# A graph network in four layers: later starts for GpSimd's scatter of edge counts and for its gathers in layers 2 and 3

## The chip, the cores and the metric

The kernel runs on one core of one Trainium2 chip. The metric is device time of one execution, in microseconds. The core has five engines that run their own queues in order and meet only at semaphores: TensorE (PE, matmuls and transposes), VectorE (DVE), ScalarE (ACT), GpSimd (POOL), and SyncE (SP, which issues DMAs).

## The reference, cut to what matters

3125 nodes with 256 features, 50,000 edges sorted by destination. Four stages, each followed by a residual and a layer norm:

```python
# stage 0: weighted sum of neighbours, then a dense layer
neigh = segment_sum(edge_weight[:, None] * x[src], dst);  out = x @ w_self + neigh @ w_neigh + bias
# stage 1: attention over edges with 8 heads and edge features
alpha = leaky(a_src.h[src] + a_dst.h[dst] + sum(relu(edge_attr @ We) * h[dst]))
out = segment_sum(h[src] * softmax_by_dst(alpha), dst) + bias
# stage 2: a GCN layer (with 1/sqrt(degree)), then two GAT layers, 4 heads each,
#          each with batch norm and relu or elu
e = leaky(alpha_s[src] + alpha_d[dst]);  out = segment_sum(softmax_by_dst(e) * h[src], dst) + b
# stage 3: three GIN layers: two dense layers with batch norm on (h + segment_sum(h[src], dst))
```

## The kernel before, in words

Nodes lie in 25 tiles of 128 rows. Edges lie in 416 steps of up to 128 edges whose destinations fall into one node tile; a step's edges are the partitions. Sixteen steps are a round, and four steps are a quad. The order of the work is written out by hand for each engine, and semaphores join it. In time:

1. **Stage 0, edges.** 104 quads of four steps. POOL adds each step's message rows into tables in HBM by an indirect DMA (`l0_scatter`, L599 to L607, 416 of them). DVE also counts, beside it, how many edges share a pair of nodes (`counts`).
2. **Stage 0, nodes** (`first_layer_nodes` on PE, DVE and ACT): products for x, for the summed neighbours and for stage 1, unrolled tile by tile. At the same time POOL runs `adjacency()` (L621 to L629): 391 indirect DMAs that scatter the counts, 128 numbers of two bytes each, into the matrix `t_adj` in HBM. At most eight are in flight. The matrix is first read by the GCN layer, and later by the three GIN layers.
3. **Look-up 0** (`look_up(0, 8)` on PE, `edge_scores` on DVE, `encoded` on ACT, `score_rows` on SP): a loop of 26 rounds that finds every edge's score by matmuls with one-hot matrices. DVE adds one to the semaphore `sc_dv` as each quad is done (L1913, and L1893 in look-ups 1 and 2). The semaphore begins at 2, and look-up k ends at 2 + 104(k + 1).
4. **Softmax 0**, on DVE, PE and ACT.
5. **Sum 0** (`add_up(0)`): for each step a gathered tile of 128 rows is weighed (DVE, L2039), multiplied by a one-hot matrix (PE, L981), and added to its node tile (DVE, L2053). The rows come from POOL's `gathers(0)` (L640 to L677): one indirect DMA for each step, L651, in groups of four, with two groups in flight, into a ring of 96 steps. The first 64 steps' buffers are free early. The next ones are in use by look-up 0, and `looked_up()` (L661) waits for its end.
6. The GCN layer, a multiplication with `t_adj`.
7. **Look-up 1, softmax 1, sum 1.** Its gathers (`gathers_x`, L679 to L692) start as soon as `table1` is in HBM, and the ring holds 192 steps.
8. **Look-up 2, softmax 2, sum 2**, with `gathers(2)` and a ring of 96 steps, started as soon as `table2` is in HBM.
9. Three GIN layers, bound by PE's matmuls, and the last norm.

POOL's program is at L694 to L703: `adjacency()`, a wait for all its scatters, a memset (L697) that DVE waits for ahead of sum 0, then `gathers(0)`, the masks of the GCN layer, `gathers_x()`, `gathers(2)`. It is one queue in order. In look-ups 1 and 2 the loop takes two rounds in one pass.

Of the kernel before, what the change touches and what calls it, by code (L numbers as in the profile page):

```python
# [13 lines left out]
S = ET + NT - 1  # L14
SB, SQ = 4, 104
UN, HU = 16, 8
# [30 lines left out]
QU = 4  # L47
# [21 lines left out]
def build(nc, a):  # L69

    with ExitStack() as ctx:
# [31 lines left out]
        def place(g, i, h):  # L103

            return h + (3, 0, 6)[g] if i is LAPS[g] else h
# [224 lines left out]
        def done(name):  # L330

            if name not in stage:
                stage[name] = (sem("s_" + name), 0)
            return stage[name][0]

        def count(name, n):

            return done(name), stage[name][1] + n
# [8 lines left out]
        def written(j):  # L347

            u = j % (2 * NACC)
            return (moved + gath)[u], 16 * (L0K if u < NACC else 0) + 16 * (j // (2 * NACC) + 1)  # L350

        def landed(g, i, c):

            return gath[c % NACC], counts_at[NACC + c % NACC] + 16 * GU * (S // (NACC * GU) * g + RG[g] // (NACC * GU) * i + c // NACC + 1)
# [228 lines left out]
        @block.gpsimd  # L583
        def _(pool):
            pool.memset(prev_i, -1).then_inc(done("carry_set"), 1)
            pool.memset(flat_a[:, 6400:6400 + D], 0.0).then_inc(done("zeroed"), 1)
            pool.iota(iota[:, :], [[1, CW]], 0, 0, allow_small_or_imprecise_dtypes=True).then_inc(done("iota"), 1)
            pool.iota(iota_p[:, :], [[0, 1]], 0, 1, allow_small_or_imprecise_dtypes=True).then_inc(done("iota"), 1)
            pool.memset(ones[:, :], 1.0).then_inc(done("iota"), 1)
            pool.memset(flat_a[:, 5376:6400], 0.0).then_inc(done("zeroed"), 1)  # L590

            pool.wait_ge(*count("te", 1))
            for to, source, landing in ((key_i, a["dst2"], "key_rows"), (srow_i, a["src2"], "src_rows"), (ew_g, a["ew2"], "ew_rows"), (attr_g, a["attr"], "attr_rows")):
                for b in range(SB):
                    pool.indirect_dma_start(to[:, b, :], None, source, bass.IndirectOffsetOnAxis(ap=te_i[:, b:b + 1], axis=0)).then_inc(done(landing), 16)

            pool.sem_inc(done("hot_s"), UN // QU)

            def l0_scatter(k, q, first=False):  # L599
                pool.wait_ge(*count("l0_evac", k + 3))  # L600
                pool.wait_ge(*count("l0_sidx", k + 1))
                for u in range(L0H):
                    if not first:
                        pool.wait_ge(moved[u], 16 * k)
                    pool.sem_inc(done("l0_prev" if u == L0H - 1 else "pool_go"), 1)
                    pool.indirect_dma_start(t_neigh[u], bass.IndirectOffsetOnAxis(ap=idx_b[:, q * L0H + u:q * L0H + u + 1], axis=0),  # L606
                                            msg[:, q * L0H + u, :], None, compute_op=ALU.add).then_inc(moved[u], 16)  # L607

            pool.sem_inc(done("l0_prev"), 3)
            pool.wait_ge(*count("zero_tab", 16 * NACC))  # L610
            l0_scatter(0, 0, first=True)
            with pool.Fori(0, L0IT - 1) as i:
                for q in range(1, L0N + 1):
                    l0_scatter(L0N * i + q, q % L0N)
            for q in range(1, L0N):
                l0_scatter(L0N * (L0IT - 1) + q, q)
            for u in range(L0H):
                pool.wait_ge(moved[u], 16 * L0K)
            pool.sem_inc(done("l0_scat_all"), 1)

            def adjacency():  # L621

                pool.wait_ge(*count("adj_zero", 16 * CLEAR * NG))
                pool.wait_ge(*count("counts", 1))
                for j in range(EDGES_T):
                    if j >= 2 * NACC:
                        pool.wait_ge(*written(j - 2 * NACC))
                    pool.indirect_dma_start(t_adj, bass.IndirectOffsetOnAxis(ap=adj_x[:, j:j + 1], axis=0), counts[:, j:j + 1],  # L628
                                            None).then_inc((moved + gath)[j % (2 * NACC)], 16)  # L629

            def carry_ends(name, ready):

                pool.wait_ge(*ready)
                for i, n in enumerate(SEQ):
                    if i >= 2:
                        pool.wait_ge(*count("agg_mm_" + name, i - 1))
                    pool.sem_inc(done("pool_go"), 1)
                    pool.tensor_scalar(ends_at[0:EQ, i % 2, :], iota[0:EQ, :], carry_d[:, n:n + 1], None, ALU.is_equal).then_inc(done("ends_" + name), 1)  # L638

            def gathers(g, tab, w, ready, n):  # L640

                def four(i, c, first=False):

                    if c >= 2:
                        pool.wait_ge(*landed(g, i, c - 2))
                    elif not first:
                        pool.wait_ge(*landed(g, i - 1, RS // GU + c - 2))
                    pool.sem_inc(done("pool_go"), 1)
                    at = place(g, i, c // 2)
                    for u in range(c % 2 * GU, c % 2 * GU + GU):  # L650
                        pool.indirect_dma_start(around[g][at][:, u, 0:w], None, tab, bass.IndirectOffsetOnAxis(ap=idx_a[:, at * HU + u:at * HU + u + 1], axis=0)  # L651
                                                ).then_inc(gath[c % NACC], 16)

                def into(i, h, first=False):

                    pool.wait_ge(idx_ready, (S // HU) * g + (RS // HU) * i + h + 1)
                    pool.sem_inc(done("pool_go"), 1)
                    four(i, 2 * h, first)
                    four(i, 2 * h + 1, first)

                def looked_up():  # L661

                    for h in range(2):
                        pool.wait_ge(hot_kept[h], 16 * (S // QU // 2) + 16)
                    pool.wait_ge(*count("sc_dv", 2 + S // QU))

                pool.wait_ge(*count(ready, n))
                pool.wait_ge(*count("kept", 16 * min(g + 1, 2)))
                for h in range(RS // HU):
                    if g == 0 and h == 8:  # L670
                        looked_up()
                    into(0, h, first=(g == 0 and h == 0))
                with pool.Fori(1, LAPS[g]) as i:
                    for h in range(RS // HU):
                        into(i, h)
                for h in range(LEFT[g]):
                    into(LAPS[g], h)  # L677

            def gathers_x():  # L679

                pool.wait_ge(*count("table1", 16))
                pool.wait_ge(*count("kept", 32))
                for n in range(S // HU):
                    if n >= RG[1] // HU:
                        pool.wait_ge(msg_ready, S + HU * n - RG[1] + HU)
                    for c in (2 * n, 2 * n + 1):
                        if c >= 2:
                            pool.wait_ge(*landed(1, 0, c - 2))
                        pool.sem_inc(done("pool_go"), 1)
                        for u in range(c % 2 * GU, c % 2 * GU + GU):  # L690
                            pool.indirect_dma_start(x_rows[n % (RG[1] // HU)][:, u, :], None, table[1],  # L691
                                                    bass.IndirectOffsetOnAxis(ap=src_x[:, n * HU + u:n * HU + u + 1], axis=0)).then_inc(gath[c % NACC], 16)  # L692

            adjacency()  # L694
            for u in range(2 * NACC):
                pool.wait_ge((moved + gath)[u], counts_at[u])
            pool.memset(early_sb[:, :].rearrange("p (u w) -> p u w", w=GW)[:, :, D + 8:D + 9], 1.0).then_inc(done("early_one"), 1)  # L697
            gathers(0, table[0], D, "table0", 16)
            carry_ends("gcn", (step_mm, RS + S))
            gathers_x()  # L700
            gathers(2, table[2], D, "table2", 16)
            for l in range(3):
                carry_ends(f"gin{l}", (step_mm, RS + 3 * S) if l == 0 else count(f"agg_mm_gin{l - 1}", NC))  # L703
# [1651 lines left out]
```

## Time and profile before

| | |
|---|---|
| device time, median of 3 runs | 4290.07 us (4288.07 to 4296.16) |
| span of the profiled execution | 5597.1 us |
| the profiled execution's own time beside its span | the page gives none |
| PE busy | 3296.1 us, 59% of the span |
| DVE busy | 2608.5 us, 47% |
| POOL busy | 2329.1 us, 42% |
| ACT busy | 1784.1 us, 32% |
| HBM traffic | 404.03 MB read, 141.04 MB written |

A span is the time from the first to the last instruction. Busy shares are averages over stages with different limits. Here the span is well above the median of the runs, so the table's microseconds belong to the recorded execution. POOL's busy time is that of building descriptors for its DMAs, not of moving data. "issue" names idle time in which an engine waited for nothing that the profile shows, and "remote" an event whose source it doesn't know.

### The profile page before, as it was taken

The page shows a single profiled execution, that of the slowest core. Times are in us where ns is not written, and L with a number is a line of the kernel's source. Part 1 is how long each engine was busy: PE and PEld are TensorE (multiplying, and loading weights), DVE is VectorE, ACT ScalarE, POOL GpSimd, SP SyncE. Part 2 cuts the span into 40 slices and gives each one's busy share as a digit, 9 for nine tenths or more (in the row PEclk, how much of TensorE's full clock was granted, in tenths as well). Part 3 has the DMA queues.
Part 4 walks back from the last instruction along what each step waited for, and adds up shares of the span by engine and source line. Part 5 has one row for each costly group of instructions (what it writes and reads, how often), then busy time and mean ns, then how long its engine had stood idle before and what let it go on. Part 6 is the DMA issues. An engine that isn't in the chain of part 4 may idle for free. (4 is left out here: it accounts for less than half of the span.)

```text
span 5597.1 us, 67496 instructions
## 1 busy us (share of the span) xinstructions
PE 3296.1 (59%) x16088; PEld 2121.1 (38%) x16089; DVE 2608.5 (47%) x6268; ACT 1784.1 (32%) x3811; POOL 2329.1 (42%) x2110
## 2 busy tenths in 40 slices
PE   5566663111459965446702655671745565999998
PEld 4444442100337742223701522340623333444454
DVE  7666772010249884447201744680654458021213
ACT  3444441000349953334200133460033346020212
POOL 5777887777230046662174065306046640000000
PEclk7887886555679977667755866895866676999999
DMA  8988885100245532232512500004622231313131
GB/s 223 182 181 177 151 138 127 51 22 0 78 121 149 148 97 86 84 88 91 184 33 63 145 22 21 12 14 131 189 61 86 86 112 60 104 61 104 60 106 40
DMA packets 413937, 543.83 MB, mean 97 GB/s; under 512 B 139432, under 2 KB 303361, under 8 KB 413363
## 3 DMA queue, kind: packets, MB, share of 16 engines
q1 hardware_dynamic: 250806, 305.92, 19.5%
q0 software_dynamic: 126368, 178.93, 15.5%
q10 hardware_dynamic: 36573, 56.91, 2.9%
q8 instruction: 62, 1.02, 0.1%
q14 instruction: 128, 1.05, 0.1%
HBM read 404.03 MB, written 141.04 MB: 97 GB/s over the span
## 5 line engine op out<-in xcount | busy, mean ns | idle before, releaser
L981 PE MATMUL ps<-shared_sb,onehot 128*128 128x264 f32 (+1 forms) x1600 | 597.6, 491 | 381.2 <-issue 238.1
L2053 DVE TENSOR_TENSOR accum<-accum,ps 128x264 f32 (+1 forms) x1248 | 530.8, 425 | 528.1 <-issue 341.8
L606 POOL DMA_INDIRECT t_neigh<-resid_sb,idx_b x416 | 655.9, 1577 | 217.8 <-issue 99.5
L1289 ACT ACTIVATE onehot<-iota,drel 128x128 f32<-128x128 f32 x1248 | 381.7, 388 | 1057.2 <-PE ps L904 697.3
L1040 PE MATMUL ps<-score_sb,shared_sb 128*128 128x512 f16 (+1 forms) x3150 | 641.7, 364 | 17.8 <-DVE shared_sb L2082 17.7
L651 POOL DMA_INDIRECT score_sb<-table,idx_a x192 | 200.1, 1042 | 920.4 <-issue 459.6
L981 PEld LDWEIGHTS ps<-shared_sb,onehot 128*128 128x128 f32 x1600 | 315.2, 229 | 664.5 <-issue 596.7
L771 PE MATMUL ps<-score_sb,onehot 128*128 x832 | 299.8, 523 | 330.7 <-DVE onehot L1737 323.0
L651 POOL DMA_INDIRECT shared_sb<-table,idx_a x384 | 363.0, 945 | 240.1 <-ACT idx_a L1272 129.5
L628 POOL DMA_INDIRECT t_adj<-counts,early_sb x391 | 410.0, 1049 | 122.0 <-issue 122.0
L638 POOL TENSOR_SCALAR onehot<-iota,carry_d 98x512 bf16<-98x512 f32 x28 | 43.6, 1562 | 976.8 <-PE ps L1057 814.0
L1040 PEld LDWEIGHTS ps<-score_sb,shared_sb 128*128 128x128 bf16 x3150 | 309.1, 99 | 339.1 <-issue 11.4
L691 POOL DMA_INDIRECT resid_sb<-table,src_x x224 | 212.3, 948 | 360.2 <-DVE shared_sb L2039 243.0
L771 PEld LDWEIGHTS ps<-score_sb,onehot 128*128 128x128 f32 x832 | 205.2, 258 | 408.3 <-issue 371.5
L881 PE MATMUL ps<-not_lo,lo_hot 128*128 128x400 bf16 x416 | 135.9, 367 | 306.1 <-DVE score_sb L1886 151.5
L1886 DVE TENSOR_REDUCE score_sb<-ps 128x400 f32 x208 | 119.6, 575 | 337.2 <-remote 263.1
L651 POOL DMA_INDIRECT resid_sb<-table,idx_a x192 | 181.5, 945 | 191.9 <-DMA t_resid<-resid_sb 92.4
L2119 DVE TENSOR_TENSOR resid_sb<-resid_sb,ps 128x256 f32<-128x256 f32 x50 | 20.7, 421 | 504.9 <-remote 397.7
L2039 DVE TENSOR_TENSOR shared_sb<-shared_sb,ps 128x256 f32<-128x256 f32 x512 | 212.8, 416 | 84.2 <-issue 60.0
L902 PE MATMUL ps<-score_sb,onehot 128*128 x832 | 226.1, 416 | 39.8 <-DVE score_sb L1908 23.9
L2291 DVE TENSOR_TENSOR accum<-accum,ps 128x1024 f32<-128x1024 f32 (+1 forms) x21 | 23.2, 1107 | 484.2 <-PE ps L1057 483.9
L1187 ACT ACTIVATE resid_sb<-ps 128x1024 f32<-128x1024 f32 x104 | 106.4, 1023 | 436.1 <-PE ps L780 243.1
(390 smaller groups left out, 6578.7 us busy)
## 6 DMA issues: line engine op xcount, KB each, us to landing
score_sb<-t_adj SPq DMA_DIRECT2D x105, 640.0 KB, 3.9
accum<-t_hot SPq DMA_DIRECT2D x208, 256.0 KB
accum<-t_drel SPq DMA_DIRECT2D x208, 128.0 KB
shared_sb<-t_key SPq DMA_DIRECT2D x104, 256.0 KB
t_hot<-shared_sb SPq DMA_DIRECT2D x104, 256.0 KB
t_adj<-accum ACTq DMA_DIRECT2D x70, 320.0 KB
shared_sb<-t_adj SPq DMA_DIRECT2D x35, 640.0 KB, 9.3
t_neigh<-accum ACTq DMA_DIRECT2D x4, 3328.0 KB
```

Source lines behind the costliest of these rows:

```text
L606: pool.indirect_dma_start(t_neigh[u], bass.IndirectOffsetOnAxis(ap=idx_b[:, q * L0H + u:q * L0H + u + 1], axis=0), msg[:, q * L0H + u, :], ...
L628: pool.indirect_dma_start(t_adj, bass.IndirectOffsetOnAxis(ap=adj_x[:, j:j + 1], axis=0), counts[:, j:j + 1], None).then_inc((moved + gath ...
L651: pool.indirect_dma_start(around[g][at][:, u, 0:w], None, tab, bass.IndirectOffsetOnAxis(ap=idx_a[:, at * HU + u:at * HU + u + 1], axis=0) ...
L691: pool.indirect_dma_start(x_rows[n % (RG[1] // HU)][:, u, :], None, table[1], bass.IndirectOffsetOnAxis(ap=src_x[:, n * HU + u:n * HU + u ...
L771: mm = pe.matmul(ps[:, 2 * h + u // 2, (u % 2) * D:(u % 2) * D + D], hot_t0[:, h, u * P:(u + 1) * P], hrows[:, bass.ds(at[u], 1), 0:D], st ...
L881: pe.matmul(ps[:, b if k == 0 else q % 2, 0:n_to * NT * H], lo_hot[:, q, :], not_lo[:, to, :].unsqueeze(2).to_broadcast([P, n_to, H, NT]), ...
L902: mm = pe.matmul(ps[:, 4 + j, 0:GW], hot, hrows[:, bass.ds(at[q * QU + j], 1), :], start=True, stop=True)
L981: pe.matmul(ps[:, RING[(HU * h + u) % len(RING)], 0:w], onehot[:, h % 2 * HU + u, :], around[g][place(g, i, h)][:, u, 0:w], start=True, st ...
L1040: mm = pe.matmul(ps[:, 2 * (i % 3) + f, 0:w], h_gin[:, t, m, f * P:(f + 1) * P], ring["gin"][:, at % HOLD, c, 0:w], start=(t == 0 and m == ...
L1289: last = act.activation(onehot[:, h % 2 * HU + u, :], iota[:, 0:P], ACT.Abs, bias=drel[:, bass.ds(step + u, 1)], scale=-1.0)
L2039: dve.tensor_tensor(v, of_src, now_w[:, u, 0:H].unsqueeze(2).to_broadcast([P, H, D // H]), ALU.mult).then_inc(msg_ready, 1)
L2053: dve.tensor_tensor(to, to, bank.unsqueeze(1), ALU.add).then_inc(step_acc, 1)
```

## The change

POOL gets three more waits, each on `sc_dv`. The scatter of counts starts when twelve quads of look-up 0 are done (three rounds of sixteen steps). The gathers of sum 1 start when sixteen quads of look-up 1 are done, and those of sum 2 when sixteen quads of look-up 2 are (two passes of their loop). Nothing else changes, and no order within POOL's queue does.

```diff
+            def looking_up(k, n):
+
+                pool.wait_ge(*count("sc_dv", 2 + S // QU * k + n))
+
             def adjacency():
 
+                looking_up(0, 3 * UN // QU)
                 pool.wait_ge(*count("adj_zero", 16 * CLEAR * NG))
                 pool.wait_ge(*count("counts", 1))
...
                 pool.wait_ge(*count(ready, n))
                 pool.wait_ge(*count("kept", 16 * min(g + 1, 2)))
+                if g > 0:
+                    looking_up(g, 16)
                 for h in range(RS // HU):
...
                 pool.wait_ge(*count("table1", 16))
                 pool.wait_ge(*count("kept", 32))
+                looking_up(1, 16)
                 for n in range(S // HU):
```

## Rows read from the trace of the kernel before

**Rows 1.** The page: its span, and busy time by engine.
```profile
span 5597.1 us, 67496 instructions
PE 3296.1 (59%) x16088; PEld 2121.1 (38%) x16089; DVE 2608.5 (47%) x6268; ACT 1784.1 (32%) x3811; POOL 2329.1 (42%) x2110
```
**Rows 2.** Windows: stretch, length, busy us (count) by engine, clock, DMA share, GB/s.
```profile
905.00:1440.00 535.00, 92.38 (x230) 59.61 (x230) 56.53 (x98) 18.15 (x44) 411.51 (x392) 0.53 0.13 32
1440.00:1523.00 83.00, 45.23 (x186) 35.59 (x187) 21.06 (x53) 32.41 (x83) 0.11 (x1) 0.71 0.28 85
```
**Rows 3.** Source view of L628, the scatter: ns min/median/max, first and last start.
```profile
L628 POOL DMA_INDIRECT t_adj<-counts,early_sb x391: 954/959/7867, 909.9 to 1437.7; - x196
```
**Rows 4.** Timeline: start, us, engine, line, operation, count, idle before and its releaser.
```profile
978.27 0.42 DVE L2119 TENSOR_TENSOR resid_sb<-resid_sb,ps 128x256 f32<-128x256 f32 x1 [10.78 <-issue]
978.75 2.07 PE L802 MATMUL ps<-weights,shared_sb 128*128 128x256 f32 x4 [9.13 <-issue]
979.98 0.96 POOL L628 DMA_INDIRECT t_adj<-counts,early_sb  x1 [0.30 <-issue]
981.25 0.95 POOL L628 DMA_INDIRECT t_adj<-counts,early_sb  x1 [0.30 <-issue]
989.47 0.42 DVE L2119 TENSOR_TENSOR resid_sb<-resid_sb,ps 128x256 f32<-128x256 f32 x1 [10.78 <-remote]
```
**Rows 5.** Windows of L1913 alone, one for each quad of look-up 0.
```profile
1540.00:1620.00 80.00, 3.78 (x3) 0.55 0.41 118
1640.00:2000.00 360.00, 115.75 (x90) 1.00 0.59 148
```
**Rows 6.** Windows of L1889 alone, one for each quad of look-ups 1, 2.
```profile
2785.00:3045.00 260.00, 1.55 (x6) 0.50 0.13 31
3045.00:3185.00 140.00, 23.53 (x94) 0.90 0.67 188
3785.00:3925.00 140.00, 2.22 (x9) 0.52 0.38 114
```
**Rows 7.** Source view of L2053, the add of sums 0, 1 and 2.
```profile
L2053 DVE TENSOR_TENSOR accum<-accum,ps x416: 423/426/434, 2077.0 to 2632.7; 128x265 f32 x139
L2053 DVE TENSOR_TENSOR accum<-accum,ps x416: 422/423/431, 3221.6 to 3708.4; 128x264 f32 x139
L2053 DVE TENSOR_TENSOR accum<-accum,ps x416: 422/423/431, 4097.4 to 4653.8; 128x264 f32 x139
```
**Rows 8.** Timeline of PE in sum 1, after POOL's last gather.
```profile
3583.22 5.38 PE L981 MATMUL ps<-shared_sb,onehot 128*128 128x264 f32 x16 [0.35 <-DVE accum L2053]
3588.95 5.38 PE L981 MATMUL ps<-shared_sb,onehot 128*128 128x264 f32 x16 [0.35 <-DVE accum L2053]
```
**Rows 9.** Timeline of POOL in softmax 0 and at the start of sum 0.
```profile
2019.38 3.62 POOL L651 DMA_INDIRECT score_sb<-table,idx_a  x1 [405.69 <-issue]
2023.30 0.94 POOL L651 DMA_INDIRECT score_sb<-table,idx_a  x1 [0.31 <-issue]
2024.55 0.95 POOL L651 DMA_INDIRECT score_sb<-table,idx_a  x1 [0.30 <-issue]
...
2048.14 7.04 POOL L651 DMA_INDIRECT score_sb<-table,idx_a  x1 [0.30 <-issue]
...
2081.06 0.94 POOL L651 DMA_INDIRECT resid_sb<-table,idx_a  x1 [3.38 <-ACT idx_a L1272]
```
**Rows 10.** Source view of L1889 in look-up 1.
```profile
L1889 DVE TENSOR_REDUCE score_sb<-ps x104: 247/248/259, 2778.2 to 3186.9; 128x96 f32 x104
```
**Rows 11.** Timeline of POOL after its last scatter of counts.
```profile
1440.17 0.11 POOL L697 MEMSET early_sb<- 128x8 f32 x1 [1.39 <-DMA t_adj<-counts,early_sb]
```
**Rows 12.** Timeline in look-up 0: a reduction on DVE and a gather beside it.
```profile
1533.68 1.29 DVE L1913 TENSOR_REDUCE score_sb<-score_sb 128x1088 f32 x1 [0.23 <-issue]
1534.00 0.96 POOL L651 DMA_INDIRECT resid_sb<-table,idx_a  x1 [0.30 <-issue]
```
**Rows 13.** Timeline of PE in sum 0: one step beside POOL's gathers.
```profile
2172.44 1.22 PE L981 MATMUL ps<-score_sb,onehot 128*128 128x265 f32 x2 [2.97 <-issue]
```
**Rows 14.** DMA queues: kind, packets, MB, share of 16 engines.
```profile
q8 instruction: 62, 1.02, 0.1%
q14 instruction: 128, 1.05, 0.1%
```

## The prediction

> **What bounds the kernel now.** I began with the page: 5597.1 us of span, no engine above 59% busy [rows 1]. The page gives no other time of its execution, and the runs had a median of 4290.07 us, 1307 us below this span. Durations below come from the recorded execution; I must first say what of it the runs can contain.
>
> The windows view cuts the span by stage [rows 2]. PE, DVE and ACT are nearly idle for 535 us (905 to 1440) while POOL is busy 411 us with the scatter of counts, although the node products of layer 0 are waiting to be done. The source view of L628 gives 391 scatters [rows 3], one every 1.26 us [rows 4]. Beside them the timeline shows four matmuls and one DVE add every 11.2 us, though the products wait only for the add four before them; POOL never falters. Counting quads (four steps) in the look-ups gives the same picture [rows 5, 6]: look-up 0 does 90 quads in 360 us alone (4.0 us each), but 3 in 80 us beside gathers; look-up 1 does 94 in 140 us alone (1.49 us each), but 6 in 260 us while gathers run and just after; look-up 2 does 9 in 140 us so. I call this the crawl.
>
> Is the crawl in the runs? I add up what would go without it.
> - Nodes: 905 to 1523 is 618 us. The part without POOL took 83 us. The other 535 us hold 92 us of PE work, partly beside 57 us on DVE [rows 2], and 8 us in which PE waits for the first biased rows; free, I put them at 108 us (an estimate). So 191 us free, 427 saved.
> - Look-ups: 80 us for 3 quads (12), 260 us for 6 (9), 140 us for 9 (13): 446 saved.
> - The three sums over edges take 555.7, 486.8 and 556.4 us from first to last add [rows 7]. Alone, eight steps take 5.73 us, 0.72 us a step [rows 8], while a gather takes 1.25 us (0.95 and 0.30 between) [rows 9]. With 96 gathers in hand at the start, POOL has 320 more: 4 + 320 x 1.25 + 8 = 412 us, for sums 0 and 2. Sum 1 has its gathers from the start of look-up 1 on, 192 of them ahead: it ends 416 x 1.25 + 8 = 528 us after that start and begins 189 us after it (155 for 104 quads; 34 from the last quad at 3186.9 [rows 10] to the first add at 3221.6), so 339 us. Saved 144 + 148 + 144 = 436.
>
> 427 + 446 + 436 = 1309, and 5597 - 1309 = 4288 us beside a median of 4290. So I take the runs to have no crawl, and POOL at its recorded pace. Then POOL's DMAs bound sums 0, 1 and 2, and what counts is how early POOL starts.
>
> **The change part by part.** Three waits on POOL, each of nothing but a semaphore; no DMA, instruction or byte goes away. POOL is in order, so behind each wait stand all later scatters and gathers.
>
> First wait: `adjacency()`, free at 905 now, waits for 12 quads of look-up 0. Let L be the end of look-up 0 (2018 here) and a the spacing of POOL's DMAs.
> - Look-up 0 alone takes 104 x 4.0 = 416 us; twelve quads are done at L - 416 + 48 = L - 368.
> - 391 scatters at 1.26: 494 us, end at L + 126. Before, scatters and 64 gathers (494 + 80 = 574 us) began some 191 us ahead of look-up 0 and lay under nodes and look-up (191 + 416 = 607 us): all hidden. That cover is gone.
> - Waiting for the last landings and the memset behind them, then the first gather: 4 us (the memset starts 1.39 us after POOL's last scatter [rows 11]).
> - 416 gathers at 1.25: 520 us, none early now. The last starts at L + 650; landing, weighing, product and add 10 us: L + 660.
> - DVE holds POOL up in the softmax that follows look-up 0 [rows 9]: 9 of 32 gathers took longer than 1 us where 0.95 is usual, one 3.62 and two 7.0, 18 us too much in all. Before, it fell into slack (the 96 were in hand by 2077); now it is on the path: L + 678.
> - Before: the first gather beyond the 96 at 2081.06, so L + 63, and 320 x 1.25 + 10: L + 473.
> The sum ends 205 us later. In general it is 487a - 405 with scatters at a + 0.01: a = 1.25 gives 204, and a = 0.95, were the 0.30 between them the recording's alone, 58. I take 205, the spacing of the rows, which the account above bears out; both ends stay for the range. The matmul loop needs 0.72 us a step, so it follows the gathers, and only late. SP and DVE wait for these semaphores no earlier than in that sum (DVE for the memset, SP ahead of the residual's return).
>
> Freeing the nodes from the scatter: nothing in the runs by the account above; below nothing it can't cost, above it the third rival has the price.
>
> Second wait: gathers of sum 1 start 16 quads into look-up 1, 16 x 1.49 = 24 us later. They end at 24 + 520 + 8 = 552 us instead of 528; the loop alone would at 189 + 298 + 8 = 495. Price 24 us; at a = 0.95 it is nothing (403 + 24 is under 495).
>
> Third wait: of sum 2, 24 us too. Only 96 gathers fit ahead: 120 us, done 144 us into a look-up and softmax of 189. Nothing; were there less than 144 us of cover, it would cost the difference.
>
> Sum: 205 + 24 = 229 us; 4290 + 229 = 4519, and I say 4515.
>
> One rule speaks for more. The rows first: a gather that started at 1534.00, during DVE's reduction of 1533.68 to 1534.97, took 0.96 us [rows 12], and the long ones above stood beside scans and SCALAR_TENSOR_TENSOR. The Trainium skill (SBUF — State Buffer, the "DVE blocks DMA" trap) says that a DMA issued from GpSimd waits for its descriptors while DVE holds the shared port with a two-port operation. If L1913 were one, some of 104 x 1.29 = 134 us would lie on the 391 scatters, now wholly beside look-up 0, and the time would go to as much as 4653; by the row it doesn't.
>
> **The rivals.**
> - A smaller loss. POOL faster when nothing is recorded: at a = 0.95, 58 + 0, so 4348 us. Or sum 0 runs slower than 0.72 us a step because PE, half idle, stays at the lower of its two clocks: beside gathers one step's two matmuls took 1.22 us [rows 13], where a batch of sixteen alone took 5.38 [rows 8]. Then both versions need 508 us for the sum and only the start moves, from L + 59 to L + 140: 81 + 24, so 4395. Against it: the account closes with 412.
> - No difference. It needs 200 us from somewhere else to cancel, so only a mixture of the first rival and the next.
> - Faster: the crawl is partly real, and afflicts only straight code and loops just entered. For it: each crawl seen in a look-up was in its first two rounds, quads 3 to 9 or so, so that the trace can't say how a loop in full swing bears POOL's DMAs; that is just where the waits are put. If a = 0.95, POOL gives back 416 x 0.3 = 125 in the first stage (with 0.30 between its scatters too), and 96 + 33 + 96 = 225 in the sums, and 350 us of real crawl fit into 4290. All of it removed, less 58: 3998. More likely the look-up then crawls in the nodes' place (494 us of scatters are merely moved), and if 150 of them come back, less 58, the time is about 4198. Against it: the account closes without it; the loop of sum 0, in full swing, stands still beside gathers as well (2.97 us ahead of one step [rows 13]); and the crawl is even, not in bursts. A rule that would make it real is in the Trainium skill (Runtime: NRT & Kernel Launch, Instruction fetch mechanics): engines fetch their code by DMA in blocks of 16 KiB. The two instruction queues moved 190 packets in the whole span [rows 14], far too few for a stall at each of some 40 products.
> - The change doesn't do what it says: excluded, the semaphore of look-up 0 can't reach 14 before its twelfth quad.
>
> **How the numbers follow.** Full loss (4450 to 4550) 0.62; smaller loss (4340 to 4450) 0.14; no difference 0.08; faster 0.16, about 4198. By 0.2% of 4290 (9 us, what a measurement can tell): slower 0.76, same 0.08, faster 0.16. The range 4280 to 4550 leaves out the faster case and a loss beyond the rows.
>
> **What would show it.** In the profile after: nodes done some 190 us after 905 and L628's first start near 1145; POOL without a gap from there to the last gather of sum 0, if the crawl doesn't stretch look-up 0 again. The recorded span can't settle the time: there the crawl is only moved (191 + 48 + 494 us, and 73 quads of 292, and 68 for the 64 gathers: 1093 us against 1113), so I expect it to stay within some 50 us of 5597 while the runs grow by 225. The prediction is wrong if the runs get no longer; the failed step is then that the runs have no crawl, or that POOL bounds sum 0.

## The result and the profile after

The changed kernel takes 4475.02 us (median of 4 runs, 4471.44 to 4480.86), the kernel before 4290.94 us (median of 4, 4288.07 to 4296.16): ratio 1.0427, interval 1.0412 to 1.0442, 184 us slower. The forecast was 4515 us, range 4280 to 4550.

The page of the changed kernel:

```profile
span 4471.7 us, 67497 instructions
PE 3248.9 (73%) x16088; PEld 2087.4 (47%) x16089; DVE 2593.2 (58%) x6268; ACT 1791.5 (40%) x3811; POOL 2298.1 (51%) x2110
```

Here span and median agree, which they did not in the record shown ahead of the prediction [rows 1]. So the kernel before was recorded a second time, unchanged (the first experiment below). That record has a span of 4283.9 us beside runs of 4285 us, and all comparisons that follow are against it; I call it "before, recorded again". Nothing in that record, or in the changed kernel's, crawls beside POOL's DMAs. This is its timeline in the nodes, at the place of [rows 4]: start, duration, engine, line, operation, count, idle before and its releaser.

```profile
966.23 1.41 DVE L2119 TENSOR_TENSOR resid_sb<-resid_sb,ps 128x256 f32<-128x256 f32 x4
966.79 1.10 PE L802 MATMUL ps<-weights,accum 128*128 128x256 f32 x4 [2.90 <-DVE resid_sb L2119]
```

The gap between such groups is 3 us here, where [rows 4] had 9 to 11. The stages, in windows (length, busy us and count of PE, PEld, DVE, ACT and POOL, clock, DMA share, GB/s). First before, recorded again: nodes, then look-up 0.

```profile
905.00:1038.00 133.00, 96.21 (x428) 79.36 (x428) 75.42 (x150) 49.59 (x128) 104.61 (x94) 0.83 0.61 178
1038.00:1485.00 447.00, 403.14 (x2663) 311.30 (x2661) 371.38 (x464) 381.92 (x416) 333.10 (x349) 0.99 0.72 153
```

The same of the changed kernel:

```profile
910.00:1042.00 132.00, 95.04 (x428) 79.12 (x428) 76.28 (x151) 50.26 (x128) 0.00 (x0) 0.82 0.60 180
1042.00:1496.00 454.00, 400.25 (x2663) 309.33 (x2661) 372.07 (x464) 382.56 (x415) 307.08 (x321) 0.99 0.68 136
```

In the nodes POOL has gone from 105 busy us to none, and the stage takes 132 us instead of 133. Taking the scatter away from the nodes gives them a microsecond.

Now the lines that the sum was made of, in the changed kernel: the scatter of counts and what POOL waited for ahead of it, the quads of look-up 0, and the adds of sums 0, 1 and 2 (source views, as [rows 3, 7]; L633 was L628, L1921 was L1913, L2061 was L2053).

```profile
L633 POOL DMA_INDIRECT t_adj<-counts,early_sb x391: 952/958/7041, 1089.3 to 1602.2; - x196
  DVE score_sb L1921: 182.6, 1
L1921 DVE TENSOR_REDUCE score_sb<-score_sb x104: 1285/1286/1290, 1042.1 to 1495.7; 128x1088 f32 x104
L2061 DVE TENSOR_TENSOR accum<-accum,ps x416: 422/425/434, 1622.4 to 2136.3; 128x265 f32 x139
L2061 DVE TENSOR_TENSOR accum<-accum,ps x416: 419/421/431, 2469.2 to 2843.4; 128x264 f32 x139
L2061 DVE TENSOR_TENSOR accum<-accum,ps x416: 417/421/430, 3113.3 to 3529.1; 128x264 f32 x139
```

The same of before, recorded again:

```profile
L628 POOL DMA_INDIRECT t_adj<-counts,early_sb x391: 957/962/7873, 904.0 to 1412.8; - x196
L1913 DVE TENSOR_REDUCE score_sb<-score_sb x104: 1285/1286/1289, 1038.1 to 1484.7; 128x1088 f32 x104
L2053 DVE TENSOR_TENSOR accum<-accum,ps x416: 422/425/433, 1544.2 to 1973.2; 128x265 f32 x139
L2053 DVE TENSOR_TENSOR accum<-accum,ps x416: 418/422/431, 2305.0 to 2656.0; 128x264 f32 x139
L2053 DVE TENSOR_TENSOR accum<-accum,ps x416: 418/421/430, 2925.8 to 3342.1; 128x264 f32 x139
```

In that kernel POOL's 65th gather of sum 0, the first into a buffer that look-up 0 uses, starts 22.7 us after the last quad:

```profile
1507.40 1.93 POOL L651 DMA_INDIRECT score_sb<-table,idx_a  x1 [0.30 <-issue]
```

It waited for nothing ("issue", 0.30): POOL came to it so late. The look-up didn't hold POOL up here.

Now read the last starts of the adds. The first scatter starts 185.3 us later (1089.3 against 904.0), and sum 0 ends 163.1 us later (2136.3 against 1973.2), sum 1 187.4 us later, sum 2 187.0, the kernel 187.8. So between these two records the first wait costs 163, the second 24, the third nothing, and all of it is there by the end of sum 1. (Some 6 us of the 163 were there before any of the waits: in the changed kernel's record stage 0's last scatter starts at 905.2, in the other at 899.2. The runs of the first wait alone, below, give 157.)

POOL's own timeline in the changed kernel (columns as above): first scatter, the scatters that took long in softmax 0, and the passage to the gathers.

```profile
1089.30 0.99 POOL L633 DMA_INDIRECT t_adj<-counts,early_sb  x1 [182.59 <-DVE score_sb L1921]
1090.60 0.96 POOL L633 DMA_INDIRECT t_adj<-counts,early_sb  x1 [0.31 <-issue]
...
1497.96 3.65 POOL L633 DMA_INDIRECT t_adj<-counts,early_sb  x1 [0.30 <-issue]
1513.27 1.90 POOL L633 DMA_INDIRECT t_adj<-counts,early_sb  x1 [0.30 <-issue]
...
1535.49 7.04 POOL L633 DMA_INDIRECT t_adj<-counts,early_sb  x1 [0.30 <-issue]
...
1602.17 0.95 POOL L633 DMA_INDIRECT t_adj<-counts,early_sb  x1 [0.31 <-issue]
1604.50 0.11 POOL L705 MEMSET early_sb<- 128x8 f32 x1 [1.38 <-DMA t_adj<-counts,early_sb]
1605.47 1.00 POOL L656 DMA_INDIRECT resid_sb<-table,idx_a  x1 [0.85 <-issue]
```

The spacing is 0.95 and 0.30 us, as in [rows 9]. When look-up 0 ends (1495.7), POOL has still 107 us of scatters to issue; softmax 0 needs nothing of them, but sum 0 can't take a step before 1605. DVE's weighing in sum 0 (busy us, mean ns, idle before and what ended it) shows what the sum is short of, rows that gathers haven't brought:

```profile
L2047 DVE TENSOR_TENSOR shared_sb<-shared_sb,ps 128x256 f32<-128x256 f32 x192 | 79.8, 415 | 107.6 <-DMA shared_sb<-table,idx_a 107.3 <-ACT shared_sb L1307 0.3
L2047 DVE TENSOR_TENSOR score_sb<-score_sb,ps 128x256 f32<-128x256 f32 x96 | 39.9, 416 | 52.6 <-DMA score_sb<-table,idx_a 52.6
L2047 DVE TENSOR_TENSOR resid_sb<-resid_sb,ps 128x256 f32<-128x256 f32 x96 | 39.5, 416 | 56.1 <-DMA resid_sb<-table,idx_a 47.3 <-issue 7.3 <-ACT shared_sb L1307 1.5
L2047 DVE TENSOR_TENSOR early_sb<-early_sb,ps 128x256 f32<-128x256 f32 x32 | 13.3, 416 | 17.7 <-DMA early_sb<-table,idx_a 17.7
```

Of 234 us that DVE idles ahead of its 416 weighings, 225 end with the landing of a gather.

And the second wait, on POOL's first gather of sum 1 (L699 was L691):

```profile
2305.63 1.03 POOL L699 DMA_INDIRECT resid_sb<-table,src_x  x1 [76.96 <-DVE score_sb L1901]
```

It comes 24.5 us after the look-up's first quad (2281.1). Of the 77 us that POOL idles there, only 25 are the change's: before, recorded again, it idled 51.7 for the table.

### The profile page after: what moved, and what is told of

Read it like the earlier page. It is cut to its first block and busy times, and to the rows that moved or that the text cites. A ratio compares the mean times of both kernels' runs of the same rounds, so it can differ in the third digit from the quotient of the medians.

```text
span 4471.7 us, 67497 instructions
## 1 busy us (share of the span) xinstructions
PE 3248.9 (73%) x16088; PEld 2087.4 (47%) x16089; DVE 2593.2 (58%) x6268; ACT 1791.5 (40%) x3811; POOL 2298.1 (51%) x2110
## 5 line engine op out<-in xcount | busy, mean ns | idle before, releaser
L606 POOL DMA_INDIRECT t_neigh<-resid_sb,idx_b x416 | 654.9, 1574 | 218.2 <-issue 95.8
L633 POOL DMA_INDIRECT t_adj<-counts,early_sb x391 | 392.9, 1005 | 303.5 <-DVE score_sb L1921 182.6
L2061 DVE TENSOR_TENSOR accum<-accum,ps 128x264 f32 (+1 forms) x1248 | 527.8, 423 | 11.5 <-issue 4.5
L656 POOL DMA_INDIRECT score_sb<-table,idx_a x192 | 181.5, 945 | 222.4 <-DVE score_sb L1901 111.2
L699 POOL DMA_INDIRECT resid_sb<-table,src_x x224 | 211.5, 944 | 145.1 <-DVE score_sb L1901 77.0
L989 PE MATMUL ps<-resid_sb,onehot 128*128 128x265 f32 (+1 forms) x384 | 148.8, 508 | 139.0 <-DVE resid_sb L2047 70.3
L1551 ACT ACTIVATE shared_sb<-ps,vecs 128x512 f32<-128x512 f32 (+1 forms) x42 | 26.4, 641 | 546.3 <-PE ps L1161 546.3
L788 PE MATMUL ps<-shared_sb,resid_sb 128*128 128x256 f32 x832 | 226.5, 422 | 1.8 <-issue 1.8
L656 POOL DMA_INDIRECT resid_sb<-table,idx_a x192 | 181.5, 945 | 59.9 <-issue 58.4
```

The costliest lines, as they stand in the source:

```text
L788: mm = pe.matmul(ps[:, 4 + 2 * h + u // 2, (u % 2) * D:(u % 2) * D + D], eq[:, h * L0H + u, :], slots[:, h * L0H + u, 0:D], start=True, st ...
L989: pe.matmul(ps[:, RING[(HU * h + u) % len(RING)], 0:w], onehot[:, h % 2 * HU + u, :], around[g][place(g, i, h)][:, u, 0:w], start=True, st ...
L2061: dve.tensor_tensor(to, to, bank.unsqueeze(1), ALU.add).then_inc(step_acc, 1)
```

## The experiments

Each set of experiments was run beside runs of the kernel before of its own; a difference is always against those. From one set of runs to the next the median of before moved from 4285 to 4305 us, so absolute times of different sets are not compared.

**1. The kernel before, unchanged, recorded again.**

> The kernel before, unchanged, for a second recorded execution. Theory A (the crawl is a matter of the recording and next to none of it is in the runs): the run takes 4290 us whatever the record shows, and the record need not be 5597 us long again. Theory B (the crawl belongs to the kernel, and the runs have a good part of it): the record is 5597 us again, with adds of sum 0 spread over some 555 us. A second record of 4290 us would let stages of before and after be compared directly: I then expect nodes of 137 to 190 us, look-up 0 in 416 to 455 us, sum 0 in 412 us.

Measured: 4285.81 us (one run), span 4283.9. The crawl of the first record is not in it. It belonged to that one execution; the account 427 + 446 + 436 had taken it out rightly in sum.

**2. The first wait alone** (the changed kernel without the other two).

```diff
-                if g > 0:
-                    looking_up(g, 16)
...
-                looking_up(1, 16)
```

> The changed kernel without the second and third wait: only the scatter starts at quad 12 of look-up 0. Theory A: POOL bounds sum 1 from the start of its gathers on, so taking out the second wait gives its 24 us back and the third gives nothing: 4475 - 24 = 4451 us. Theory B (the later waits spare look-ups 1 and 2 a real crawl): longer than 4475.

Measured: 4442.10 us, ratio 1.0371 (1.0347 to 1.0394), 157 us over before.

**3. The two later waits alone** (the kernel before with just those lines).

> The kernel before with the second and third wait alone. Theory A: 4290 + 24 = 4314 us. Theory B: below 4290, as look-ups 1 and 2 begin without POOL beside them. A mixture in which the two cancel would be 4290.

Measured: 4309.19 us, ratio 1.0053 (1.0036 to 1.0070), 24 us over before. 157 + 24 = 181, the whole within 3 us: the prices add.

**4. The kernel before with eight scatters of counts instead of 391** (`EDGES_T = 8`).

> The kernel before with 8 of the 391 scatters of edge counts (the rest of the counts are left out, so the GCN and GIN sums lack most edges). It prices everything that the scatter costs where it stood in the kernel before. Theory A: the scatter was hidden, but look-up 0 took 4.36 us a quad beside scatters after the change and 4.0 alone, and the nodes 137 us after it: 4290 less 30 to 50 us, so 4240 to 4260. Theory B: lower by hundreds, down to 3860 (427 us of nodes).

Measured: 4247.08 us, ratio 0.9913 (0.9892 to 0.9933), 38 us under before. Its record has a clean look-up 0 and sum 0:

```profile
L1913 DVE TENSOR_REDUCE score_sb<-score_sb x104: 1285/1286/1289, 1040.7 to 1465.1; 128x1088 f32 x104
L2053 DVE TENSOR_TENSOR accum<-accum,ps x416: 422/424/433, 1525.0 to 1939.4; 128x265 f32 x139
```

Sum 0 ends 474.3 us after the last quad, which is the prediction's L + 473. But in the real kernel before it was 488.5. And the look-up takes 424 us here, 447 and 454 in the two kernels above. Windows of the quads alone, 200 us in which this kernel's POOL stands idle:

```profile
1140.00:1340.00 200.00, 64.31 (x50) 1.00 0.60 148
```

and the same stretch of the changed kernel, with scatters beside:

```profile
1140.00:1340.00 200.00, 58.63 (x46) 1.00 0.71 135
```

50 quads against 46, at the same granted clock: 4.0 us each alone, 4.35 beside POOL's DMAs. That is what is real of the crawl. The same stretch shows where it arises. First the kernel with eight scatters, then the changed one: the two longest waits of the look-up for DMAs of its own, and those DMAs' queue (packets, MB, share of 16 engines).

```profile
ACT shared_sb L1262 <- DMA t_hot<-shared_sb: 9.8, 25, 1.0
DVE lo_hot L1879 <- DMA lo_w<-t_lo: 4.2, 10, 0.9
q1 hardware_dynamic: 37319, 29.63, 59.9%
...
ACT shared_sb L1270 <- DMA t_hot<-shared_sb: 29.0, 40, 1.4
DVE lo_hot L1887 <- DMA lo_w<-t_lo: 22.6, 22, 1.9
q1 hardware_dynamic: 33925, 26.95, 69.0%
```

The engines' instructions take as long as before (L1913 and L1921 have a median of 1286 ns both). What grows is the wait for the look-up's own DMAs, 14 us to 52 in these 200, and fewer packets of theirs keep the DMA engines busy for longer.

From these four I put the theory anew: with scatters in place POOL is one serial chain from the first scatter to the end of sum 0, and what moves its start moves the end. Four kernels tested it.

**5 and 6. The first wait at one quad, and at 24** (the changed kernel with `looking_up(0, 1)` and `looking_up(0, 24)`).

> The changed kernel, but the scatter waits for one quad of look-up 0 instead of twelve; the two later waits stay. Theory (corrected after the first four runs): POOL is a serial chain from the scatter's start to the end of sum 0, 391 x 1.26 + 5 + 416 x 1.25 us plus what DVE holds it up, in the kernel before as in the changed one, so each microsecond by which the scatter starts earlier comes back whole. The first twelve quads took 47 us in the changed kernel's profile (1042.1 to 1089.3), eleven of them 46: the time goes from 4475 to about 4429. Rival (a loop just entered crawls beside POOL's DMAs, as in the one slow recording of before): starting the scatter in the first round of the loop brings the crawl back, and the time stays at 4475 or grows.

> The changed kernel, but the scatter waits for 24 quads of look-up 0 instead of twelve. Theory: twelve more quads at 4.2 us, nothing of the delay absorbed: 4475 + 50 = 4525 us (4518 to 4532). Rival (part of the loss is contention of the scatter with look-up 0, not the late start): with 12 of 92 quads less beside the scatter a part of it comes back, and the time stays below 4515.

Measured: 4436.98 us, ratio 1.0308 (1.0290 to 1.0325), and 4529.06 us, ratio 1.0526 (1.0510 to 1.0542), both against 4302.20. Over before that is 135 and 227 us; twelve quads had cost 184. From 1 to 24 quads it is 92 us, 4.0 a quad; forecast were 96. The scatter and the add of sum 0, of the kernel with one quad:

```profile
L633 POOL DMA_INDIRECT t_adj<-counts,early_sb x391: 954/958/7047, 1053.0 to 1566.1; - x196
L2061 DVE TENSOR_TENSOR accum<-accum,ps x416: 423/426/433, 1586.4 to 2100.4; 128x265 f32 x139
```

and of the one with 24:

```profile
L633 POOL DMA_INDIRECT t_adj<-counts,early_sb x391: 954/958/7051, 1153.3 to 1665.0; - x196
L2061 DVE TENSOR_TENSOR accum<-accum,ps x416: 422/425/433, 1685.3 to 2199.1; 128x265 f32 x139
```

From the first scatter to the last add it is 1047.4 us, 1045.8, and 1047.0 in the changed kernel. The chain has one length wherever in look-up 0 it starts. (From a start in the nodes, in the kernel before, it is 1069: there POOL's DMAs took some 34 us more than 0.95 each and not 18, the first scatter alone 7.87 us, and it waited a few us longer for landings. That is why a start 185 us later made sum 0 end only 163 us later.) So neither rival (a crawl in the first round, a contention that a later start eases) has a part in the loss.

**7. Half the scatters** (the changed kernel with `EDGES_T = 196`).

> The changed kernel with 196 of the 391 scatters of counts (half of the edge counts left out, so the GCN and GIN layers add up less; their matmuls stay the same). Theory: POOL's chain is 195 x 1.26 = 246 us shorter, the first 64 gathers are done before look-up 0 ends (1089 + 247 + 80 = 1416 against about 1480), and sum 0 then ends 474 us after look-up 0's last quad, as with eight scatters in the kernel before (1465.1 and 1939.4), at about 1951 instead of 2136: 4475 - 185 = 4290 us (4280 to 4305), all of the first wait's price gone, the second wait's 24 us left. Rival (the loss is the scatter's lying beside look-up 0 rather than POOL's serial time): half of it stays, 4475 - 80 = 4395 or so.

Measured: 4313.07 us, ratio 1.0027 (1.0017 to 1.0037), 11 us over before. In absolute terms it is above the range given, in a set of runs whose before was 17 us above that of the first four kernels; of the first wait's price nothing is left, not half. Its sum 0 ends at 1975.8, 475.4 us after its last quad at 1500.4. That it is 11 us over before and not 24 fits its look-up 0, 452 us long, against 464 in the record of the next kernel, whose POOL has work beside all of it.

**8. 375 scatters of 391 in the kernel before** (`EDGES_T = 375`).

> The kernel before with 375 of its 391 scatters of counts (16 columns of counts left out). It tells whether the kernel before had slack in POOL's chain. The prediction had put 33 us of it there: scatters and 64 gathers, 574 us, under 607 us of nodes and look-up 0; by that 16 scatters less change nothing, 4285 to 4290. Theory now: no slack at all, since the nodes took 134 us beside the scatter, not 191: 16 x 1.26 = 20 us less, about 4268 (4263 to 4272).

Measured: 4300.11 us, ratio 0.9997 (0.9987 to 1.0006): no change, and my corrected theory missed. (The prediction's slack of 33 us would have given no change, but the slack is not that large: POOL waits 23 us here with 20 us of scatters gone.) Its POOL timeline shows why: between the 64th gather and the 65th it waited.

```profile
1488.67 0.94 POOL L651 DMA_INDIRECT early_sb<-table,idx_a  x1 [0.30 <-issue]
1512.59 3.62 POOL L651 DMA_INDIRECT score_sb<-table,idx_a  x1 [22.98 <-issue]
```

The last quad of this record is at 1510.3 and sum 0 ends at 1984.5, 474.2 us later. So there are two limits, and sum 0 ends at the later one: the chain from the first scatter (1069 us in before, recorded again: 904.0 to 1973.2), and the look-up's end + 474. In before, recorded again, they stand at 1973 and 1959; beside this kernel, with the look-up at 464 us, sixteen scatters less left the second. The kernel before has both limits within some 15 us of each other, in this or that order, and 20 us less of the one buy nothing by themselves. The records of the last three kernels below, whose code is that of before through sum 0, show it with all 391 scatters: look-up 0 takes 463 to 467 us in them, and sum 0 ends 474.5 to 475.1 after it. In before, recorded again, and in the kernel of the third experiment it takes 447 and 448, sum 0 ends 488.5 and 485.5 after it, and the chain of 1069 and 1066 us is the later limit. What makes look-up 0 longer in one record than in another no run shows.

**9 to 11. The two later waits, one by one** (the kernel before with the third wait alone at 16 quads, the third alone at 104, the second alone).

```diff
                 pool.wait_ge(*count("kept", 16 * min(g + 1, 2)))
+                if g > 0:
+                    looking_up(g, 16)
```

The second kernel has 104 in place of 16. The third has one line instead, ahead of the gathers of sum 1: `pool.wait_ge(*count("sc_dv", 2 + S // QU + 16))`.

> The kernel before with the third wait alone (gathers of sum 2 after 16 quads of look-up 2). Theory: sum 2 ends at the later of two limits, counted from the look-up's start: d + 416 x 1.25 + 8 = d + 528 when POOL is late by d, and 189 + 4 + 320 x 1.25 + 8 = 601 when its ring of 96 is full by the end of the softmax. With d = 24 the second stands: no change, within 3 us of before. Rival (gathers in the first rounds and the look-up hold each other up, so that the wait gives or costs a few us): a difference of 5 us or more either way.

> The kernel before with the third wait at the last quad of look-up 2 (104 instead of 16). Theory: d = 158, the length of look-up 2 in the profile after, and 158 + 528 = 686 against 601: 85 us longer than before (75 to 90). A linear price, as the second wait has, would give 158.

> The kernel before with the second wait alone (gathers of sum 1 after 16 quads of look-up 1). Theory: POOL bounds sum 1 from its first gather, so the wait costs its own length, 24 us, as both later waits together did. Rival (the 24 us of the pair are shared by both waits): about 12.

Measured, against 4304.86: third at 16, 4301.66 us, ratio 0.9996 (0.9988 to 1.0005); third at 104, 4383.76, ratio 1.0184 (1.0169 to 1.0198), 79 us more; second alone, 4327.77, ratio 1.0050 (1.0037 to 1.0063), 23 us more. So the pair's 24 us are the second wait's, and the third is free until its cover is used up. The record with 104 quads: the wait's end, and the sums 1 and 2.

```profile
2894.85 1.88 POOL L655 DMA_INDIRECT score_sb<-table,idx_a  x1 [240.36 <-DVE score_sb L1899]
...
L2059 DVE TENSOR_TENSOR accum<-accum,ps x416: 418/419/430, 2315.6 to 2664.7; 128x264 f32 x139
L2059 DVE TENSOR_TENSOR accum<-accum,ps x416: 418/420/430, 2928.1 to 3434.7; 128x264 f32 x139
```

From the end of sum 1 to that of sum 2 it takes 770.0 us, and 684.9 with 16 quads (2673.2 to 3358.1): 85.1 more, as forecast (the medians give 82).

No experiment points to a version with these waits that beats the kernel before. What could be had by thinning POOL's work ahead of sum 0 is bounded by the fourth: 38 us, with the scatter all but gone.

## Why the prediction was right, and where its sizes were off

The direction, the mechanism and the likeliest case held; the size was 229 us for a measured 184 (187 between the two records).

**No crawl in the runs.** Right, and now shown by the second record. Its parts were less exact than its sum: the nodes take 133 us, not 191, look-up 0 447, not 416, and the three sums 429, 351 and 416, not 412, 339 and 412. That is 58 us less, 31 more and 33 more, and so 4288 beside 4290 was partly luck: a sum that closes doesn't vouch for its parts. The errors in nodes and look-up then came out in the first wait.

**First wait: 205 forecast, 163 measured.** Three terms of the sum were mis-sized:
- Twelve quads at L - 368. Measured 1089.3 against 1495.7, L - 406, since look-up 0 is 454 us long in this record, with the scatter beside it, and not 416: 38 us less. I had taken its pace from [rows 5], 90 quads in 360 us, in a stretch with no DMA of POOL beside it.
- Scatters and 64 gathers "all hidden" in the kernel before. They weren't. The cover, nodes and look-up, was 581 us (904 to 1484.7) where I had 607, and the 65th gather started 603 us after the first scatter where I had 574, since scatters in the nodes and gathers in softmax 0 were held up beside DVE's work, and some landings were waited for longer. Sum 0 ended at L + 488.5 instead of L + 473: 15 us less to lose.
- Look-up 0 taken to end at the same time in both. It ended 11 us later in the changed kernel: 6 because stage 0 did, 2 less in the nodes, 7 more in look-up 0 itself. Of the 7 no run shows that they are the change's: the kernel with the first wait alone has a look-up 0 of 442 us.
205 - 38 - 15 + 11 = 163.

The other terms held. 391 scatters with their hold-ups took 514 us (forecast 494 + 18; the hold-ups fell on scatters and not on gathers, since the scatter still ran in softmax 0), then 2.4 us to the gathers' first (4), and 531 us from there to the last add (530): L + 641 in all, 678 less the 38.

**Freeing the nodes: nothing.** Right: 132 us against 133.

**Second wait: 24.** Measured 24.3 between the records (707.1 us from the end of sum 0 to that of sum 1, against 682.8), 24 and 23 in the runs of the third and the last kernel.

**Third wait: nothing,** as it needs 144 us of a cover of 189. Right at 16 quads, and what it would cost beyond the cover is the difference, as the kernel with 104 showed.

**"DVE blocks DMA" and L1913.** The scatters kept their pace beside look-up 0, with a median of 0.958 us; the row's verdict on that reduction stands, and none of the 134 us came. By the Trainium skill (SBUF — State Buffer, the "DVE blocks DMA" trap) they could have, had the reduction been a two-port operation. In softmax 0 scatters were held up beside some of DVE's operations:

```profile
1497.16 3.62 DVE L1953 SCALAR_TENSOR_TENSOR score_sb<-score_sb 128x3328 f32<-128x3328 f32 x1
1502.04 9.00 DVE L1956 TENSOR_TENSOR_SCAN accum<-reset_f,ps 104x512 f32<-104x512 f32 x8 [1.26 <-PE ps L932]
1512.06 9.03 DVE L1960 TENSOR_TENSOR_SCAN accum<-reset_r,accum 104x512 f32<-104x512 f32 x8 [1.02 <-PE ps L936]
```

Beside the first a scatter took 3.65 us, beside the scans that read accum four took 1.90 to 1.93, and beside the SCALAR_TENSOR_TENSORs that follow two took 6.52 and 7.04; beside the scans that read PSUM they kept 0.95. Which of these are two-port operations no run shows.

**Rivals.** POOL faster when not recorded: no, 0.95 + 0.30 is the pace of a record whose span is that of the runs. PE at its lower clock as the bound of sum 0: no; the first wait would have cost 81 and not 157, and the constant 1047 us from first scatter to last add, at POOL's spacing, is POOL's length and not PE's. Real crawl in loops just entered: no, the kernel with the wait at one quad lost 135 us, less than with twelve. Code fetched in blocks as a cause: there was no stall left for it to explain.

**What I said would show it.** POOL without a gap, the first scatter late: right (1089, not 1145, as the nodes were shorter). Wrong: that the recorded span stays within 50 us of 5597. It was 4471.7. The step that failed there is that I took the crawl for a property of recording, while it was one of a single execution; had I recognised that, 5597 would not have been carried into a forecast of the next record. It had no part in the time.

## What to carry to other kernels

Where an in-order queue feeds a later stage through a long chain of small DMAs, ask for its whole length from its first item to the end of that stage, and compare it with the other path: a wait at its head costs nearly its full length as soon as the two are near each other (the scatter started 185 us later here, and sum 0 ended 163 later), however idle the engine looks, and a wait in front of a chain with spare time costs nothing until the spare is used. Take the pace of a stage from a stretch that has the same neighbours as it will have. When span and median disagree, record again before building sums on the record.

## What the runs showed of the hardware

- One execution of an unchanged program was recorded at 5597.1 us and the next at 4283.9, with POOL's busy time the same (2329.1 and 2319.3 us) and the other engines standing still beside POOL's indirect DMAs in the first. No run here shows why.
- A quad of look-up 0 takes 4.0 us with POOL idle and 4.35 beside its indirect DMAs, at a granted clock of 1.00 in both. The instructions are no longer (1286 ns for L1913's reduction in both); the waits for the look-up's own DMAs grow from 14 to 52 us in 200, and 33,925 packets of its queue take 69.0% of the DMA engines where 37,319 took 59.9%. What of the DMA path they share with POOL's was not tried.
- An indirect DMA of 128 rows, a gather or a scatter that doesn't add, occupies POOL for 0.95 us with 0.30 between two, in a look-up, a softmax or a sum (the adding scatters of stage 0, L606, take 1.54). Beside some DVE operations it takes longer, and of two kinds of scan only one held it up: the scatters kept 0.95 us beside eight scans that read PSUM, and took 1.9 beside those that read accum.
